# Where the reciprocal roots stand in GpSimd's queue of gathers, and where VectorE scales by them, in a gathering mixture-of-experts stage

## The chip, the cores and the metric

The kernel runs on one core of a Trainium2 chip. The metric is the device time of one execution in microseconds. A core has TensorE (PE in the rows; PEld is its weight load), VectorE (DVE), ScalarE (ACT), GpSimd (POOL), SyncE (SP) and 16 DMA engines; the engines run their own instruction queues in order and meet at semaphores.

## The reference, cut to what matters

The program is a network of four layers on an image batch of 4 x 64 channels x 48 x 48. Each layer is x = x + conv(norm(x)) followed by tokens t = t + ffn(norm(t)). The part in question is the convolution and the feed-forward part of layer 2:

```python
# L2_conv: a deformable depthwise 3x3 convolution
xp = einsum('bchw,oc->bohw', x, pw_w)
off = einsum('bchw,oc->bohw', xp, off_w) + off_b          # 9 points, (dy, dx) each
sampled = bilinear_gather(xp, y + off_y, x + off_x)       # 4 corners per point
out = einsum('bckhw,ck->bchw', sampled, dw_w)
# L2_ffn: mixture of 8 experts, the two best per token
logits = xf @ gate_w + gate_b
probs = softmax(logits)
top2_vals, top2_idx = top_k(probs, 2)
for e in range(8):
    out += weight[:, e] * (gelu(xf @ W1[e] + b1[e]) @ W2[e] + b2[e])
```

xf is the token after a layer norm: (t - mean) / sqrt(var + 1e-5). The feed-forward part of layer 2 can begin on a token as soon as the convolution has been added to it.

## The kernel before, in words

The tokens X lie as 128 partitions x 72 slots x 64 channels; a slot holds one token of each partition. A chunk is CH = 8 slots, so there are NCH = 9 chunks. `mixture_ffn` computes a feed-forward part; it is called for layers 0, 1 and 2. For layer 2 it is called with `sampling` set (the gathering of the deformable convolution runs inside it) and with `following` set (the layer norm for layer 3 of each finished chunk runs inside it as well). Its tiles are named l2f_. The branches with `sampling` are those that the change touches.

A slot's gather is nine indirect DMAs, one for each of the 3 x 3 points, issued by GpSimd from `Gather.pool`, L1918: 128 rows of 4 x 64 values from a table in DRAM into one of four row buffers (NBUF = 4). GpSimd may issue slot s when slot s - 4 has been read. VectorE then multiplies the rows by the corner weights in place (`weigh` of the sampling, L1936), TensorE sums the four corners by matmuls with the identity (L1968, this is what reads the buffer free), and VectorE multiplies by the taps, sums over points and adds to X (`finish`, L1979 to L1983).

The gathers run two chunks ahead of the experts (AHEAD = 2). In chunk i of the expert loop VectorE handles, for k = 0 to 7, slot 8(i + 2) + k of the gathering and slot 8i + k of the experts (`combine`: multiply TensorE's eight expert outputs by the weights, L1044, and sum them, L1061). The gathering ends with chunk 6 (`sampled_chunks` = 7); chunks 7 and 8 have experts alone.

The expert matmuls of chunk i + 1 need its norm. VectorE takes mean, centre, squares and variance (L976 to L987, and L682, L684 for the norm of layer 3), GpSimd raises the variance to the power -0.5 (`root`, L934, one instruction), and VectorE scales the centred tokens by it (L994, L688) and splits them into a high and a low part (L84, L1002). TensorE turns the parts (`turn`, L1149), ScalarE copies them (`turned`, L1245), TensorE forms the router's logits (`logits`, L1155), VectorE subtracts their maximum (`shift`, L1015 to L1018), ScalarE takes the exponential, VectorE picks the two best (`gate`, L1025 to L1038).

Roots and gathers share GpSimd's queue, in the order in which they are written. VectorE waits for a root at L993. In the kernel before, all of the norm of chunk i + 1 stands at the start of chunk i, ahead of the slots. After the last chunk the stage closes with the norm of layer 3 for the last tokens, and layer 3 begins.

Of the kernel before, what the change touches and what calls it, by code (L numbers as in the profile page):

```python
# [28 lines left out]
S = BY * BX  # L29
# [813 lines left out]
def mixture_ffn(nc, name, X, ident, rev_rank, A, layer, sampling_of=None, points_of=None, table_of=None):  # L843
# [7 lines left out]
    with Stage(nc, name) as st:  # L851
# [65 lines left out]
        @block.gpsimd  # L917
        def _(pool):
            pool.memset(minus_half[:], -0.5).then_inc(s["const"], 1)
            if following:  # L920
                pool.memset(both_var[:, CH:], 1.0).then_inc(s["const"], 1)
            pool.memset(b2[:], 0.0).then_inc(s["zero"], 1)
            pool.memset(two_rows[:], 0.0).then_inc(s["zero"], 1)
            pool.wait_ge(s["zero"], 2)
            pool.memset(two_rows[0:1], 1.0).then_inc(s["const"], 1)
            pool.memset(two_rows[LOW_ROW:LOW_ROW + 1], 1.0).then_inc(s["const"], 1)
            pool.wait_ge(s["const"], CONSTS)
            if points:
                points.pool_start(pool)

            def root(c):
                pool.wait_ge(s["var"], c + 1)
                if following:
                    pool.tensor_tensor(both_rstd[:], both_var[:], minus_half[:], ALU.pow).then_inc(s["rstd"], 1)  # L934
                else:
                    pool.tensor_tensor(rstd, var, minus_half[:, 0:CH], ALU.pow).then_inc(s["rstd"], 1)

            if sampling:
                gather = sampling.gather
                gather.open(pool)  # L940
                gather.pool(pool, range(0, AHEAD * CH + 1))
                for c in range(NORM_AHEAD):
                    root(c)
                gather.pool(pool, range(AHEAD * CH + 1, AHEAD * CH + NBUF - 1))
                for i in range(sampled_chunks - 1):
                    root(i + 1)
                    gather.pool(pool, range((i + AHEAD) * CH + NBUF - 1, (i + AHEAD + 1) * CH + NBUF - 1))
                root(sampled_chunks)
                gather.pool(pool, range((NCH - 1) * CH + NBUF - 1, S))
            else:  # L950
                for c in range(NORM_AHEAD):
                    root(c)
            for i in range(sampled_chunks, NCH):
                if i + NORM_AHEAD < NCH:
                    root(i + NORM_AHEAD)
                if points and i:
                    points.pool(pool, i - 1)
            if points:
                points.pool(pool, NCH - 1)
            if following:  # L960
                for c in range(NCH, NCH + 2):
                    root(c)

        @block.vector
        def _(dve):
# [75 lines left out]
            def combine(i, sample, last_chunk):  # L1041
# [6 lines left out]
                after = dict(zip((0, 1, 2, 3, 5, 6), steps))  # L1048
                next_steps = points.vector(dve, i - 1) if points and i else ()
                next_after = dict(zip((1, 4, 7), next_steps))  # L1050
                for k in range(CH):
                    if sample:

                        r, n = divmod(k, NBUF)
                        sampling.weigh(dve, (i + AHEAD) * ROUNDS + r, n, k, i + AHEAD)
                        if k:
                            r, n = divmod(k - 1, NBUF)
                            sampling.finish(dve, (i + AHEAD) * ROUNDS + r, n)
                    weigh(k)
                    dve.wait_ge(s["y_read"], i * CH + k + 3)  # L1060
                    last = dve.tensor_reduce(mixed[:, k], scaled[:, k % 2].rearrange("p e c -> p c e"), AX, ALU.add)  # L1061
                    if k == 6 and not last_chunk:
                        shift(i + 1)
                    if k in after:
                        after[k]()
                    if k in next_after:
                        next_after[k]()
# [48 lines left out]
            def chunk(i, sample, last_chunk=False):  # L1116
                if following and i:
                    dve.wait_ge(s["added"], 2 * i)
                    following.norm.centre(dve, i - 1)
                if sampling and not last_chunk:  # L1120
                    norm(i + NORM_AHEAD, False)
                elif following:
                    follow(i - 1)
                combine(i, sample, last_chunk)
                if not last_chunk:
# [15 lines left out]
        def _(pe):  # L1141
# [53 lines left out]
                    mm = pe.matmul(ps_y[k % 2][:, e], hidden[:, e, k * P:(k + 1) * P], w2[:, e], start=False, stop=(e == E_N - 1))  # L1195
                mm.then_inc(s["y"], 1)

            TURN_LATE = 2 if NT_BUF == 1 else 1
            HIDDEN_AT = (range(0, 2), range(2, 4), range(4, 6), range(6, 8)) if points else (range(0, 3), range(3, 6), range(6, 8), ())
            LOGITS_AT = {3: range(0, 2), 4: range(2, 4), 5: range(4, 6), 6: range(6, 8)}  # L1200

            def chunk(i, sample, last_chunk=False):

                for k in range(CH):
# [11 lines left out]
                            points.project(pe, 2 * (i - 2) + k // 3)  # L1216
                    if last_chunk:
                        continue
                    if k == 1:
                        pe.wait_ge(s["logits_read"], i + 1)  # L1220
                        turn(i + 1, 0)
                    if k == TURN_LATE:
# [19 lines left out]
        def _(act):  # L1242
# [26 lines left out]
            def chunk(i, stage):  # L1269
# [3 lines left out]
                for e in range(E_N):  # L1273
                    gelu(i, 1, e)
                    if points and i >= 2 and e == E_N // 2 - 2:
                        points.copy_turned(act, m)
                    if e == E_N // 2 - 1:
                        act.wait_ge(s["turned"], (i + 1) * 2 + 1)
                        turned(0)
                act.wait_ge(s["turned"], (i + 1) * 2 + 2)  # L1280
# [1249 lines left out]
```

## Time and profile before

| | us |
|---|---|
| median of 3 runs | 3823.83 |
| lowest and highest | 3823.52, 3824.07 |
| the profiled execution, its own time | 3821.71 |
| span of the profile | 3819.8 |
| mean granted TensorE clock over the span | 0.756 |

The profile is of one execution. Its rows give times in us from the start of the span; a tile's buffer number is left out of its name. The gathering stage of layer 2 is the stretch from 1686 us, where the first gather is issued, to 2642 us, where the last scaling for layer 3 runs.

### The profile page before, as it was taken

Reading aid. Unit: us, or ns where it says so; the run is one execution under the profiler, and the core shown is the slowest. Engines: PE = TensorE matmul, PEld = TensorE weight load, DVE = VectorE, ACT = ScalarE, POOL = GpSimd, SP = SyncE. Lnnn points to the kernel's source line nnn. Section 1 sums busy time; section 2 is a strip of 40 time slices with the busy share of each in tenths; the row PEclk is TensorE's granted clock in tenths of the full one; section 3 lists DMA queues with packets and bytes.
Section 4 is the critical chain, followed back from the end, with each engine's and each line's share of the span. In section 5 each row is a group of like instructions: output and inputs, shape, how many; then the busy total and the mean of one; then the engine's idle time right before and its main releaser. Section 6 shows DMA issues by size and latency. Waiting matters only on the chain. (4 is left out here: it accounts for less than half of the span.)

```text
span 3819.8 us, 35587 instructions
## 1 busy us (share of the span) xinstructions
PE 2427.2 (64%) x13568; PEld 1869.6 (49%) x13568; DVE 2332.8 (61%) x2895; ACT 809.5 (21%) x1347; POOL 1692.2 (44%) x1499
## 2 busy tenths in 40 slices
PE   2868996980666889925566666686922455444541
PEld 2757995980233579912344444465312344334441
DVE  5982887120799678844466666673054666666656
ACT  1241553002233145400111111112100111111110
POOL 2000002000788511127777777741027777777730
PEclk7986998995889989957788888886965555555555
DMA  1000000005000011123333343331013333333321
GB/s 28 1 1 10 1 1 11 1 10 62 8 0 0 1 37 34 42 73 105 94 100 108 108 118 108 108 87 28 0 54 105 100 102 102 102 102 101 102 57 25
DMA packets 129052, 213.77 MB, mean 56 GB/s; under 512 B 47102, under 2 KB 83350, under 8 KB 128135
## 3 DMA queue, kind: packets, MB, share of 16 engines
q0 software_dynamic: 62208, 169.95, 15.4%
q1 hardware_dynamic: 66695, 41.81, 5.1%
q8 instruction: 96, 1.57, 0.2%
q14 instruction: 53, 0.43, 0.0%
HBM read 184.97 MB, written 26.69 MB: 55 GB/s over the span
## 5 line engine op out<-in xcount | busy, mean ns | idle before, releaser
L1918 POOL DMA_INDIRECT l3g_rows<-l_table,l_index x648 | 627.4, 968 | 196.8 <-issue 195.3
L1918 POOL DMA_INDIRECT l2f_rows<-l_table,l_index x648 | 624.9, 964 | 201.2 <-issue 192.5
L1968 PE MATMUL l2f_ps_sampled<-l2f_rows,ident 128*128 128x512 f32 (+1 forms) x1152 | 378.5, 486 | 218.2 <-DVE l2f_rows L1936 152.1
L1648 POOL TENSOR_TENSOR l1w_point<-l1w_hat_x,l1w_hat_a 128x1296 f32<-128x1296 f32 x100 | 291.6, 2952 | 350.7 <-ACT l1w_hat_x L1609 233.9
L1968 PEld LDWEIGHTS l2f_ps_sampled<-l2f_rows,ident 128*128 128x128 f32 x1152 | 199.9, 209 | 396.8 <-DVE l2f_rows L1936 224.6
L1693 PE MATMUL l1w_ps_acc<-l1w_part,ident 128*128 128x384 f32 x600 | 230.2, 527 | 206.6 <-DVE l1w_part L1668 206.6
L1942 DVE TENSOR_REDUCE l3g_sampled<-l3g_rows 128x576 f32<-128x2304 f32 x72 | 293.3, 4074 | 2.5
L1693 PEld LDWEIGHTS l1w_ps_acc<-l1w_part,ident 128*128 128x128 f32 x600 | 113.2, 201 | 323.5 <-DVE l1w_part L1668 234.8
L1936 DVE TENSOR_TENSOR l2f_rows<-l2f_rows,l2f_ps_near_weight 128x2304 f32<-128x2304 f32 x72 | 183.4, 2547 | 108.5 <-DMA l2f_rows<-l_table,l_index 108.5
L2215 PE MATMUL l3g_ps_turn<-ident,l3g_sampled 128*128 128x128 f32 (+1 forms) x360 | 93.0, 422 | 225.8 <-DVE l3g_sampled L1942 225.8
L2223 PE MATMUL l3g_ps_out<-l_taps_w,l3g_sampled_t 128*128 128x64 f32 (+1 forms) x720 | 182.2, 424 | 61.2 <-ACT l3g_sampled_t L2261 61.2
L1936 DVE TENSOR_TENSOR l3g_rows<-l3g_rows,l3g_ps_near_weight 128x2304 f32<-128x2304 f32 x72 | 183.4, 2547 | 51.3 <-DMA l3g_rows<-l_table,l_index 51.3
L2223 PEld LDWEIGHTS l3g_ps_out<-l_taps_w,l3g_sampled_t 128*128 128x128 f32 (+1 forms) x720 | 160.5, 317 | 101.4 <-ACT l3g_sampled_t L2261 81.2
L1253 ACT ACTIVATE l2f_hidden<-l2f_ps_hidden,l2f_b_t 128x512 f32<-128x512 f32 x144 | 93.5, 685 | 452.5 <-PE l2f_ps_hidden L1186 452.2
L1668 DVE TENSOR_TENSOR l1w_part<-l1w_v_halo,l1w_ps_share 128x1152 f32<-128x1152 f32 x100 | 135.3, 1353 | 75.1 <-DMA l1w_v_halo<-v_image 71.4
L2215 PEld LDWEIGHTS l3g_ps_turn<-ident,l3g_sampled 128*128 128x128 f32 (+1 forms) x360 | 62.6, 208 | 237.0 <-DVE l3g_sampled L1942 164.1
L1195 PEld LDWEIGHTS l2f_ps_expert<-l2f_w,l2f_hidden 128*128 128x128 f32 x1152 | 153.6, 207 | 3.8
L1679 DVE TENSOR_REDUCE l1w_ps_share<-l1w_point 128x144 f32<-128x1296 f32 x100 | 150.3, 1503 | 0.0
L1195 PE MATMUL l2f_ps_expert<-l2f_w,l2f_hidden 128*128 128x64 f32 x1152 | 149.2, 287 | 0.0
L2228 PE MATMUL l3g_ps_turn<-ident,l3g_parts 128*128 128x128 f32 x72 | 17.7, 428 | 203.5 <-DVE l3g_parts L2321 203.5
L1195 PEld LDWEIGHTS l1f_ps_expert<-l1f_w,l1f_hidden 128*128 128x128 f32 x1152 | 139.7, 191 | 5.6
L1195 PEld LDWEIGHTS l0f_ps_expert<-l0f_w,l0f_hidden 128*128 128x128 f32 x1152 | 139.9, 192 | 3.8
(533 smaller groups left out, 5142.7 us busy)
## 6 DMA issues: line engine op xcount, KB each, us to landing
l2f_rows<-l_table,l_index POOLq DMA_INDIRECT x648, 2.8
l3g_rows<-l_table,l_index POOLq DMA_INDIRECT x648
l_table<-l2x_xp SPq DMA_DIRECT2D x24, 320.0 KB
l_table<-late_xn SPq DMA_DIRECT2D x24, 320.0 KB
l1w_v_halo<-v_image SPq DMA_DIRECT2D x16, 320.0 KB
l_table<-l1f_next_zeros SPq DMA_DIRECT2D x4, 648.0 KB
load_x_channels<-in_x SPq DMA_DIRECT2D x4, 576.0 KB
v_image<-l1a_v SPq DMA_DIRECT2D x16, 144.0 KB
```

What stands on the lines that cost most here:

```text
L1195: mm = pe.matmul(ps_y[k % 2][:, e], hidden[:, e, k * P:(k + 1) * P], w2[:, e], start=False, stop=(e == E_N - 1))
L1253: act.activation(hidden[:, e, half * BANK:(half + 1) * BANK], ps_h[e % NH_BUF][:], ACT.Gelu, bias=b1_t[:, e:e + 1])\
L1648: pool.tensor_tensor(point[n % 2][:], hat_x[e][:], hat_a[(q * N + d) % 2][:], ALU.mult).then_inc(s["point"], 1)
L1668: dve.tensor_tensor(part[n % 2][:].rearrange("p (i m c) -> p i m c", i=QR, c=HD), v_h[:, q * QR + d:(q + 1) * QR + d, e * HEADS:(e + BX) * ...
L1679: dve.tensor_reduce(share[:, n % 2 * QS * HEADS:(n % 2 + 1) * QS * HEADS], point[n % 2][:].rearrange("p s (h k) -> p (s h) k", k=K2), AX, ...
L1693: mm = pe.matmul(acc[:, i, 0:BX * C], ident[:], part[n % 2][:, i * BX * C:(i + 1) * BX * C], start=(m == 0), stop=(m == NSTEP - 1))
L1918: pool.indirect_dma_start(out=self.rows[s % NBUF][:, k], out_offset=None, in_=self.table, in_offset=bass.IndirectOffsetOnAxis(ap=self.inde ...
L1936: dve.tensor_tensor(rows, rows, w.unsqueeze(2).to_broadcast([P, K2 * CORNERS, C]), ALU.mult).then_inc(self.weighed, 1)
L1942: return dve.tensor_reduce(self.sampled[n % 2][:], self.rows[n][:].rearrange("p k (r c) -> p k c r", c=C), AX, ALU.add)\
L1968: mm = pe.matmul(out, self.ident[:], self.gather.rows[n][:, points, q * C:(q + 1) * C], start=(q == 0), stop=(q == CORNERS - 1))
L2215: mm = pe.transpose(ps_t[k % 2][0:cols.stop - cols.start, m * P:(m + 1) * P], v[:, cols], ident[:])
L2223: mm = pe.matmul(ps_o[k % 2][:, 0:C], vt[k % 2][rows, m], taps_w[rows, m], start=(m == 0), stop=(m == NPAIR - 1))
```

## The change

It moves work within the layer 2 stage and leaves out or adds no instruction of the computation.

- GpSimd: root(0) follows the gathers of slots 0 to 17 (before: 0 to 16), and root(i) for i = 1 to 7 follows slot 8(i + 1) + 1 (before: slot 8(i + 1) + 2). With i = 1 that is slot 17 again.
- VectorE: the statistics of chunk i + 1 stay at the start of chunk i; the scaling and splitting move behind slot k = 1 of the chunk. The shift moves from behind slot 6 to behind slot 7.
- TensorE: the two turns move from k = 1 and 2 to k = 2 and 3, the logits from four groups of two slots at k = 3 to 6 to groups of 2, 3 and 3 at k = 4 to 6.
- ScalarE: the copy of the first turned half stands behind eight Gelus, not four.

```diff
-                gather.pool(pool, range(0, AHEAD * CH + 1))
-                for c in range(NORM_AHEAD):
-                    root(c)
-                gather.pool(pool, range(AHEAD * CH + 1, AHEAD * CH + NBUF - 1))
-                for i in range(sampled_chunks - 1):
-                    root(i + 1)
-                    gather.pool(pool, range((i + AHEAD) * CH + NBUF - 1, (i + AHEAD + 1) * CH + NBUF - 1))
-                root(sampled_chunks)
-                gather.pool(pool, range((NCH - 1) * CH + NBUF - 1, S))
+                gather.pool(pool, range(0, AHEAD * CH + 2))
+                root(0)
+                for i in range(1, sampled_chunks + 1):
+                    root(i)
+                    gather.pool(pool, range((i + AHEAD - 1) * CH + 2, min((i + AHEAD) * CH + 2, S)))
...
+                if sampling and not last_chunk:
+                    *stats, rescale, split_again = norm_steps(i + NORM_AHEAD, False)
+                    for step in stats:
+                        step()
+                    after = {1: lambda: (rescale(), split_again())}
...
-                    if k == 6 and not last_chunk:
+                    if k == (7 if sampling else 6) and not last_chunk:
                         shift(i + 1)
...
-                if sampling and not last_chunk:
-                    norm(i + NORM_AHEAD, False)
-                elif following:
+                if following and last_chunk:
                     follow(i - 1)
...
-            TURN_LATE = 2 if NT_BUF == 1 else 1
+            TURN_AT, TURN_LATE = (2, 3) if sampling else (1, 1)
...
-            LOGITS_AT = {3: range(0, 2), 4: range(2, 4), 5: range(4, 6), 6: range(6, 8)}
+            LOGITS_AT = {4: range(0, 2), 5: range(2, 5), 6: range(5, 8)} if sampling else \
+                {3: range(0, 2), 4: range(2, 4), 5: range(4, 6), 6: range(6, 8)}
...
-                    if k == 1:
+                    if k == TURN_AT:
                         pe.wait_ge(s["logits_read"], i + 1)
                         turn(i + 1, 0)
...
-                    if e == E_N // 2 - 1:
+                    if e == (E_N if sampling else E_N // 2) - 1:
                         act.wait_ge(s["turned"], (i + 1) * 2 + 1)
                         turned(0)
```

GpSimd's queue around the first roots, before the change. The first row is slot 15 (row buffer 3), each DMA row is the nine gathers of one slot, and L934 is a root.

```order
L1918 DMA l2f_rows3<-l2_table,l2_index 128x256 x9
L1918 DMA l2f_rows0<-l2_table,l2_index 128x256 x9
L934 TENSOR_TENSOR l2f_rstd<-l2f_var,l2f_minus_half 128x16
L1918 DMA l2f_rows1<-l2_table,l2_index 128x256 x9
L1918 DMA l2f_rows2<-l2_table,l2_index 128x256 x9
L934 TENSOR_TENSOR l2f_rstd<-l2f_var,l2f_minus_half 128x16
L1918 DMA l2f_rows3<-l2_table,l2_index 128x256 x9
```

The same place after the change, again from slot 15.

```order
L1918 DMA l2f_rows3<-l2_table,l2_index 128x256 x9
L1918 DMA l2f_rows0<-l2_table,l2_index 128x256 x9
L1918 DMA l2f_rows1<-l2_table,l2_index 128x256 x9
L934 TENSOR_TENSOR l2f_rstd<-l2f_var,l2f_minus_half 128x16 x2
L1918 DMA l2f_rows2<-l2_table,l2_index 128x256 x9
L1918 DMA l2f_rows3<-l2_table,l2_index 128x256 x9
```

Slot 17 (buffer 1) has moved ahead of the first root, and the second root has moved ahead of slot 18 (buffer 2), so that the first two roots stand next to each other. All later roots move ahead of one slot.

VectorE's queue at the start of chunk 1, before the change, from the end of the variance of the layer 3 norm on (L684).

```order
L684 TENSOR_SCALAR l2f_var<-l2f_var 128x8
L994 TENSOR_TENSOR l2f_xn<-l2f_xn,l2f_rstd 128x512
L688 TENSOR_TENSOR late_xn<-late_xn,l2f_rstd 128x512
L84 TENSOR_SCALAR l2f_parts<-l2f_xn 128x8x64
L1002 TENSOR_TENSOR l2f_parts<-l2f_xn,l2f_parts 128x8x64
L1936 TENSOR_TENSOR l2f_rows<-l2f_rows,l2f_ps_near_weight 128x2304
L1044 TENSOR_TENSOR l2f_scaled<-l2f_ps_expert,l2f_weight 128x512
L1061 TENSOR_REDUCE l2f_mixed<-l2f_scaled 128x64
L1936 TENSOR_TENSOR l2f_rows<-l2f_rows,l2f_ps_near_weight 128x2304
```

The same place after the change. The line numbers are those of the changed kernel: L990 and L998 were L994 and L1002, L1040 and L1062 were L1044 and L1061.

```order
L684 TENSOR_SCALAR l2f_var<-l2f_var 128x8
L1936 TENSOR_TENSOR l2f_rows<-l2f_rows,l2f_ps_near_weight 128x2304
L1040 TENSOR_TENSOR l2f_scaled<-l2f_ps_expert,l2f_weight 128x512
L1062 TENSOR_REDUCE l2f_mixed<-l2f_scaled 128x64
...
L1062 TENSOR_REDUCE l2f_mixed<-l2f_scaled 128x64
L990 TENSOR_TENSOR l2f_xn<-l2f_xn,l2f_rstd 128x512
L688 TENSOR_TENSOR late_xn<-late_xn,l2f_rstd 128x512
L84 TENSOR_SCALAR l2f_parts<-l2f_xn 128x8x64
L998 TENSOR_TENSOR l2f_parts<-l2f_xn,l2f_parts 128x8x64
```

The four instructions of scaling and splitting have moved behind the weighing and the expert sums of slots 0 and 1 of the chunk.

## Rows read from the trace of the kernel before

**Rows 1.** The page's costliest groups: the second of them. Busy us, mean ns | idle, its cause.

```profile
L1918 POOL DMA_INDIRECT l2f_rows<-l_table,l_index x648 | 624.9, 964 | 201.2 <-issue 192.5
```

**Rows 2.** Busy time of each engine in two stretches, granted clock, DMA share, GB/s.

```profile
core 0: us, PE busy (x) PEld busy (x) DVE busy (x) ACT busy (x) POOL busy (x), PEclk, DMA share, GB/s
2020.00:2080.00 60.00, 59.02 (x312) 41.65 (x310) 46.27 (x60) 11.33 (x18) 44.86 (x47) 1.00 0.36 104
2200.00:2300.00 100.00, 66.99 (x321) 45.38 (x322) 69.20 (x90) 15.20 (x23) 76.84 (x78) 0.82 0.42 121
```

**Rows 3.** GpSimd's waits from 1683 to 2660: us in total, times, longest.

```profile
POOL l2f_rows L1918 <- issue: 192.5, 635, 0.3
...
POOL l2f_rows L1918 <- PE l2f_ps_sampled L1968: 7.7, 12, 1.3
```

**Rows 4.** VectorE's waits in the stage: the longest in total, same columns.

```profile
DVE l2f_xn L994 <- POOL l2f_rstd L934: 111.2, 9, 16.3
```

**Rows 5.** GpSimd's timeline around the first two roots: start, duration, instruction, idle before.

```profile
1877.50 0.95 POOL L1918 DMA_INDIRECT l2f_rows<-l_table,l_index  x1 [0.30 <-issue]
1885.10 2.93 POOL L934 TENSOR_TENSOR l2f_rstd<-l2f_var,l2f_minus_half 128x16 f32<-128x16 f32 x1 [6.66 <-DVEq L990]
1888.23 1.43 POOL L1918 DMA_INDIRECT l2f_rows<-l_table,l_index  x1 [0.20 <-issue]
...
1899.94 0.94 POOL L1918 DMA_INDIRECT l2f_rows<-l_table,l_index  x1 [0.30 <-issue]
...
1910.35 0.95 POOL L1918 DMA_INDIRECT l2f_rows<-l_table,l_index  x1 [0.30 <-issue]
1911.32 2.94 POOL L934 TENSOR_TENSOR l2f_rstd<-l2f_var,l2f_minus_half 128x16 f32<-128x16 f32 x1
1914.45 1.42 POOL L1918 DMA_INDIRECT l2f_rows<-l_table,l_index  x1 [0.19 <-issue]
```

**Rows 6.** VectorE's timeline there: variance of chunk 0, scaling, variance of chunk 1.

```profile
1884.79 0.17 DVE L987 TENSOR_SCALAR l2f_var<-l2f_var 128x8 f32<-128x8 f32 x1
1888.07 0.69 DVE L994 TENSOR_TENSOR l2f_xn<-l2f_xn,l2f_rstd 128x512 f32<-128x512 f32 x1 [3.11 <-POOL l2f_rstd L934]
...
1905.72 0.17 DVE L987 TENSOR_SCALAR l2f_var<-l2f_var 128x8 f32<-128x8 f32 x1
```

**Rows 7.** GpSimd's timeline: its longest wait for a row buffer, and the last gather.

```profile
2117.78 0.95 POOL L1918 DMA_INDIRECT l2f_rows<-l_table,l_index  x1 [1.32 <-PE l2f_ps_sampled L1968]
...
2540.61 0.95 POOL L1918 DMA_INDIRECT l2f_rows<-l_table,l_index  x1 [0.30 <-issue]
```

**Rows 8.** Variance on VectorE, and last gather of slots 25 and 49 on GpSimd.

```profile
1992.68 0.19 DVE L684 TENSOR_SCALAR l2f_var<-l2f_var 128x8 f32<-128x8 f32 x1
...
2278.74 0.17 DVE L684 TENSOR_SCALAR l2f_var<-l2f_var 128x8 f32<-128x8 f32 x1
...
1993.92 0.95 POOL L1918 DMA_INDIRECT l2f_rows<-l_table,l_index  x1 [0.31 <-issue]
...
2278.70 0.95 POOL L1918 DMA_INDIRECT l2f_rows<-l_table,l_index  x1 [0.30 <-issue]
```

**Rows 9.** VectorE's timeline: shift and last slot of chunk 6, scaling in chunk 7.

```profile
2541.48 0.21 DVE L1015 TENSOR_TENSOR l2f_prob<-l2f_ps_turn,l2f_gate_b 128x64 f32<-128x64 f32 x1
...
2542.09 0.22 DVE L1018 TENSOR_TENSOR l2f_prob<-l2f_prob,l2f_top 128x64 f32<-128x64 f32 x1
2543.52 2.56 DVE L1936 TENSOR_TENSOR l2f_rows<-l2f_rows,l2f_ps_near_weight 128x2304 f32<-128x2304 f32 x1 [1.21 <-DMA l2f_rows<-l_table,l_index]
...
2565.97 0.69 DVE L994 TENSOR_TENSOR l2f_xn<-l2f_xn,l2f_rstd 128x512 f32<-128x512 f32 x1 [3.11 <-POOL l2f_rstd L934]
```

**Rows 10.** TensorE's timeline in chunk 7, around the first turn.

```profile
2569.18 0.99 PE L1149 MATMUL l2f_ps_turn<-ident,l2f_parts 128*128 128x128 f32 x4
2569.89 0.52 PE L1193 MATMUL l2f_ps_expert<-l2f_b_parts,l2f_two_rows 128*128 128x512 f32 x1
```

## The prediction

> **What bounds the kernel now.** I began with the page's list of costliest groups, where GpSimd's gathers of the second layer (tile l2f_rows, 648 of them) are the second entry: 624.9 us busy at 964 ns each [rows 1]. The table of stretches then tells which engine is full in that stage. In 100 us in its middle TensorE is busy 67.0, VectorE 69.2 and GpSimd 76.8 [rows 2]; by busy time nobody is full. The list of GpSimd's waits corrects that: 192.5 us of its idle time are 635 pauses of 0.3 us marked "issue", in which it waits for nothing [rows 3]. A gather thus occupies the queue for 0.95 + 0.30 = 1.25 us, a slot of nine gathers for 11.25 us, and 72 slots for 810 us. The pauses ahead of gathers in which a row buffer has not yet been read by TensorE come to 7.7 us. GpSimd's queue is the bound of this stage, and whatever holds it up shows in the end time; what it hides is free.
>
> VectorE's list looks more alarming: 111.2 us of waiting for rstd, up to 16.3 us at a time [rows 4]. But VectorE is not the bound: after each of those waits it catches up and, in the last slot of the chunk, waits for rows to land (1.21 us before the last slot of all) [rows 9]. Taking such a wait away pays only through what GpSimd waits for.
>
> **The change part by part.** *1. Start, where root(0) and root(1) now stand side by side.* Before: slot 16 ends at 1877.50 + 0.95 = 1878.45, root(0) waits 6.66 us for its variance, runs 1885.10 to 1888.03; slots 17 and 18 follow, root(1) starts at 1911.32 without a wait, slot 19 at 1914.45 [rows 5]. VectorE's side: scaling of chunk 0 starts 0.04 us after root(0); the variance of chunk 1 is ready at 1905.89, 17.82 us after that start, since router logits, shift, gate and statistics lie between [rows 6]. The 22 us of gathers between the roots cover this chain completely.
>
> After: slot 17 fills the 6.66 us. It starts at 1878.75 and lasts 11.36 us, as slot 18 did beside the same statistics (1899.94 to 1911.30) [rows 5]. Root(0) runs 1890.13 to 1893.06, scaling starts at 1893.10, and the variance of chunk 1 is there at 1893.10 + 17.82 = 1910.92. Root(1) stands directly behind root(0), so GpSimd has nothing to do from 1893.06 to 1911.06 (0.14 us from variance to root, as for root(0)): **18.0 us idle** in place of 6.7. Root(1) ends at 1914.00, slot 18 starts at 1914.20 and slot 19 at 1925.91 (11.71 us as for slot 17). That is 11.5 us later than 1914.45. Everything behind the waiting root, all of slots 18 to 71 and the later roots, moves by this. **Term 1: +11.5.** Bounds: +10.8 if neither statistics nor scaling lengthen any gather, +12.0 if both do.
>
> *2. Row buffers.* Before, VectorE stands at the scaling until root is through, so the first slot of a chunk is weighed late, TensorE reads it late, and GpSimd waits when it wants the buffer again, once per chunk and at most 1.32 us [rows 7]. Twelve such waits sum to 7.7 us; twelve ordinary pauses of 0.3 would be 3.6, so 4.1 are real loss [rows 3]. After, the slot is weighed before VectorE waits for root, and its buffer is free well before its turn four slots later. **Term 2: -4.1**; bounds 0 and -4.1.
>
> *3. The later roots, one slot earlier.* Root(2) stood behind slot 26; now it stands behind slot 25, which ends at 1994.87, and the variance was ready at 1992.87: 2.0 us to spare [rows 8]. Four more of the six later chunks have 2.0; for chunk 5 it is 2278.91 against 2279.65, only 0.74. The shift (three instructions, 0.83 us: 2541.48 to 2542.31) is moved from slot 6, where it ended before a landing wait, to slot 7, where the variance stands behind it [rows 9]. With 0.14 us to get to GpSimd, 1.0 us remains in five chunks and 0.23 is missing in one. **Term 3: +0.3**, bounds 0 and +6.0 (1 us in each of six). The exponential that the gate needs runs on ScalarE beside VectorE's addition to X, which stands between shift and gate, so I put it at nothing. The scaling itself: rstd is ready 2.93 + 0.04 us behind slot 25, while VectorE still has to await that slot's landing, weigh it (2.56 us [rows 9]) and finish the slot before it, so its wait disappears; nothing in GpSimd's queue depends on when the scaling runs. SP's table writes wait for the scaling and come somewhat later; nothing in this stage reads them.
>
> *4. The tail.* In chunk 6 and chunk 7 nothing hides the shift behind the last slot: 2 x 0.83 = 1.7. VectorE's wait of 3.11 us for rstd at 2565.97 goes, but TensorE did not wait for that result: its turn at 2569.18 follows a matmul without idle time. What goes there is the turn itself, 0.71 us on TensorE's path, put back later [rows 9, 10]. Between 0 and 0.71 I take 0.35. **Term 4: +1.3**, bounds +0.9 and +1.7. The turns, logits and copies that move within TensorE and ScalarE cost nothing elsewhere: both engines have idle time in every slot once the rows come at GpSimd's pace.
>
> *A row and a rule.* The first gather behind each root takes 1.43 us instead of 0.95 [rows 5], 0.48 longer, while VectorE's scaling starts just before it [rows 6]. The Trainium skill (SBUF — State Buffer, Who interferes with whom) says that a VectorE instruction with two SBUF inputs blocks a GpSimd instruction that reads SBUF until it has finished. By that rule the 0.48 us goes along with the scaling to a gather in the middle of a slot, the sum stays at what the rows give, and the second rival below loses ground; were the 0.48 us GpSimd's own cost of going from arithmetic to gathers, it would stay behind each root, and only term 1 would move, within its bounds.
>
> **Sum.** +11.5 - 4.1 + 0.3 + 1.3 = **+9.0 us**. The profiled execution took 3821.71 us (span 3819.8), so it would take 3830.7. The median of the runs, 3823.83, lies 2.1 above it; on that basis I predict **3832.8 us**. About 0.2%, or 7.6 us, is what a measurement of this kernel can tell from no change.
>
> **The rivals.** *Roots wait in every chunk.* If the variance comes 2 us later than worked out (TensorE lagging in the evenly paced slots), the spare 1.0 us turns into a wait of 1 us in each of six chunks: +9.0 + 6.0, 3838.8. For it: the small margin, and TensorE's granted clock, which is 0.82 in the mean over 100 us and so in part at its lower level of 1.2 GHz. Against: while TensorE is busy 59.0 us out of 60 the clock is 1.00, 2.4 GHz, so it does not lag for long [rows 2]. Chance 0.13.
>
> *The delay is too small to see.* If the 0.48 us behind a root came from the scaling and the moved scaling fell between gathers, seven times 0.48 = 3.4 us would return: +5.6, 3829.4. For it: the constant 1.43. Against: two scaling instructions of 0.69 us in a row cover at least one start in a rhythm of 1.25 us. Chance 0.17.
>
> *Faster: the two roots need no pause.* If the variance of chunk 1 were ready when root(0) ends, slot 19 would start near 1908, 6.5 us earlier than now, and the sum would be -6.5 - 4.1 + 0.3 + 1.3 = -9.0, 3814.8. It decides at 1893.1: the variance would have to be there by then and not at 1910.9. For it: the gain in the row buffers is real and root(0)'s wait of 6.66 us is filled. Against: the chain of 17.82 us starts only after root(0). Chance 0.04.
>
> **How the numbers follow.** My forecast has 0.66, with 3830 to 3836 as its own range; about 0.12 of it lies below +7.6. Slower by over 0.2%: 0.66 - 0.12 + 0.13 = 0.67. Within: 0.12 + 0.17 = 0.29. Faster: 0.04. The range 3828 to 3839 takes in the two neighbouring rivals and leaves out the fast one and the tails.
>
> **What would show it.** Right: GpSimd's second root waits about 18 us for VectorE and slot 18 starts near 1914; no gather from slot 19 on waits for TensorE over 0.3 us; the roots behind slots 25, 33, 41, 57 and 65 start 0.02 us behind a gather; the last gather ends near 2549, 7.7 us later than 2541.56 [rows 7]; VectorE no longer waits 16 us for rstd; and from the last gather to the end it takes 1.3 us longer. Wrong: a root wait well below 18 us, roots that wait 1 us and more in most chunks (term 3), or a stage end that does not follow the last gather.

## The result, and the profile after

| | before | after |
|---|---|---|
| median of 20 runs, us | 3824.14 | 3817.31 |
| lowest to highest | 3822.77 to 3829.23 | 3810.70 to 3821.23 |
| profiled execution: own time, span | 3821.71, 3819.8 | 3818.27, 3816.3 |

The ratio after to before is 0.998 (95%: 0.9974 to 0.9986). The change makes the kernel about 0.2% faster, by 6.8 us; I had predicted 9 us slower, and the time lies below my whole range. A second measurement of the same two kernels (e4 below) has 5.2 us and a ratio of 0.9989 (0.998 to 0.9998).

**The start** went as worked out. GpSimd's timeline around the first two roots, after (start, duration, instruction, idle before), answers to [rows 5]:

```profile
1887.49 0.95 POOL L1918 DMA_INDIRECT l2f_rows<-l_table,l_index  x1 [0.30 <-issue]
1888.50 2.93 POOL L934 TENSOR_TENSOR l2f_rstd<-l2f_var,l2f_minus_half 128x16 f32<-128x16 f32 x1
1909.43 2.90 POOL L934 TENSOR_TENSOR l2f_rstd<-l2f_var,l2f_minus_half 128x16 f32<-128x16 f32 x1 [18.00 <-DVEq L986]
1912.51 1.03 POOL L1918 DMA_INDIRECT l2f_rows<-l_table,l_index  x1 [0.18 <-issue]
...
1923.85 0.95 POOL L1918 DMA_INDIRECT l2f_rows<-l_table,l_index  x1 [0.30 <-issue]
```

The pause between the roots is 18.00 us. Slot 19 starts at 1923.85. **The middle** is faster than I had it. From the page, and from GpSimd's waits from 1683 to 2660, as [rows 1] and [rows 3]:

```profile
L1918 POOL DMA_INDIRECT l2f_rows<-l_table,l_index x648 | 617.9, 954 | 197.2 <-issue 189.6
```

```profile
POOL l2f_rows L1918 <- issue: 189.6, 625, 0.3
...
POOL l2f_rstd L934 <- DVEq L986: 40.3, 2, 22.3
...
POOL l2f_rows L1918 <- PE l2f_ps_sampled L1968: 6.7, 22, 0.3
```

The gathers themselves last 7.0 us less (617.9 against 624.9); the waits for row buffers are now ordinary pauses, 0.3 us at most. The last gather ends at 2541.68, 0.12 us from where it ended before, although everything from slot 18 on began late. Counted from the start of slot 1, which in this profile came 1.4 us earlier than before, it ends 1.5 us later.

**The tail** brings the rest. Busy time by stretch and granted clock, at the same times in both kernels: the start of chunk 6, then the idle gap ahead of chunk 8 and chunk 8 itself. Before:

```profile
core 0: us, PE busy (x) PEld busy (x) DVE busy (x) ACT busy (x) POOL busy (x), PEclk, DMA share, GB/s
2466.60:2491.60 25.00, 3.30 (x5) 1.45 (x6) 8.45 (x12) 0.99 (x2) 19.92 (x19) 0.50 0.44 124
2591.60:2601.60 10.00, 2.13 (x12) 1.60 (x11) 7.04 (x23) 3.10 (x4) 1.49 (x1) 0.78 0.00 0
2601.60:2611.60 10.00, 10.00 (x38) 8.58 (x37) 4.06 (x5) 2.83 (x5) 1.41 (x1) 0.50 0.30 79
2611.60:2626.60 15.00, 15.00 (x64) 14.23 (x64) 5.71 (x7) 1.38 (x2) 0.00 (x0) 0.50 0.01 1
```

After:

```profile
2466.60:2491.60 25.00, 20.04 (x84) 12.79 (x85) 20.12 (x22) 6.00 (x10) 19.96 (x18) 0.78 0.44 122
2591.60:2601.60 10.00, 5.20 (x40) 4.60 (x39) 7.25 (x24) 1.95 (x3) 0.00 (x0) 0.94 0.00 0
2601.60:2611.60 10.00, 6.06 (x22) 5.57 (x23) 5.36 (x10) 3.97 (x6) 2.89 (x1) 0.50 0.24 65
2611.60:2626.60 15.00, 15.00 (x110) 13.69 (x108) 9.35 (x11) 3.22 (x5) 0.00 (x0) 0.92 0.04 10
```

In the last row TensorE is busy 15 us out of 15 in both kernels, but at 0.50 (1.2 GHz) it does 64 matmuls and at 0.92 it does 110. The last root, which closes the stage, shows the price. GpSimd's timeline, before and then after:

```profile
2639.53 2.90 POOL L934 TENSOR_TENSOR l2f_rstd<-l2f_var,l2f_minus_half 128x16 f32<-128x16 f32 x1 [36.52 <-DVE l2f_var L684]
```

```profile
2632.60 2.90 POOL L934 TENSOR_TENSOR l2f_rstd<-l2f_var,l2f_minus_half 128x16 f32<-128x16 f32 x1 [25.21 <-DVE l2f_var L684]
```

Chunk 8 takes 11.3 us less (25.21 of idle against 36.52); chunk 7 took 3.4 more in this profile, and chunk 6's end 0.9. Behind the stage some 3 us are lost again: VectorE's wait for l3g_ps_y at the end of layer 3 is 11.62 us, before 8.04, with TensorE at 0.50 there. In a second profile of each kernel (e4 and e5 below) this wait is alike, 8.04 and 8.03, so I count the loss as chance.

### The profile page after: what moved, and what is told of

Its sections match the earlier page's. It is cut to its first block and busy times, and to the rows that moved or that the text cites. A ratio compares the mean times of both kernels' runs of the same rounds, so it can differ in the third digit from the quotient of the medians.

```text
span 3816.3 us, 35587 instructions
## 1 busy us (share of the span) xinstructions
PE 2486.0 (65%) x13568; PEld 1899.2 (50%) x13568; DVE 2332.5 (61%) x2895; ACT 809.5 (21%) x1347; POOL 1685.5 (44%) x1499
## 5 line engine op out<-in xcount | busy, mean ns | idle before, releaser
L1918 POOL DMA_INDIRECT l2f_rows<-l_table,l_index x648 | 617.9, 954 | 197.2 <-issue 189.6
L1968 PE MATMUL l2f_ps_sampled<-l2f_rows,ident 128*128 128x512 f32 (+1 forms) x1152 | 417.5, 523 | 179.0 <-DVEq L1980 146.1
L1968 PEld LDWEIGHTS l2f_ps_sampled<-l2f_rows,ident 128*128 128x128 f32 x1152 | 214.5, 222 | 385.9 <-issue 199.3
L1194 PEld LDWEIGHTS l2f_ps_expert<-l2f_w,l2f_hidden 128*128 128x128 f32 x1152 | 145.4, 198 | 3.7
L1194 PE MATMUL l2f_ps_expert<-l2f_w,l2f_hidden 128*128 128x64 f32 x1152 | 141.3, 278 | 0.0
```

Source lines behind the costliest of these rows:

```text
L1918: pool.indirect_dma_start(out=self.rows[s % NBUF][:, k], out_offset=None, in_=self.table, in_offset=bass.IndirectOffsetOnAxis(ap=self.inde ...
L1968: mm = pe.matmul(out, self.ident[:], self.gather.rows[n][:, points, q * C:(q + 1) * C], start=(q == 0), stop=(q == CORNERS - 1))
```

## The experiments

"Tail" is the time from the end of the last gather to the start of the last root, "gathers" from the start of slot 1 to the end of slot 71, both in us from the run's profile. Every run had the kernel before beside it on the same chip; its medians there were 3818.97 to 3826.2. The expectations weigh two theories: by "gathers" the gain lies in GpSimd's queue, by "clock" it lies behind the last gather, in TensorE's granted clock.

| run | gathers | tail | median | ratio to before (95%) |
|---|---|---|---|---|
| before, first profile | 842.8 | 98.0 | 3824.14 | |
| after, first profile | 844.3 | 90.9 | 3817.31 | 0.998 (0.9974 to 0.9986) |
| e1, e11 GpSimd's order alone | 848.2, 848.7 | 86.6, 89.2 | 3820.43, 3821.84 | 1.0007 (0.9998 to 1.0016), 1.0 (0.9991 to 1.001) |
| e2 all but GpSimd's order | 836.1 | 87.6 | 3806.37 | 0.9968 (0.9955 to 0.998) |
| e3 root(1) behind slot 19 | 830.9 | 88.4 | 3799.92 | 0.9953 (0.9939 to 0.9967) |
| e4 after again | 845.7 | 87.6 | 3815.04 | 0.9989 (0.998 to 0.9998) |
| e5 before again | 839.3 | 97.8 | 3819.32 | 1.0002 (0.9993 to 1.0011) |
| e6 before, 11 matmuls in the gaps | 840.4 | 97.7 | 3820.49 | 1.0002 (0.9994 to 1.0011) |
| e7 after, 11 matmuls in the gaps | 844.7 | 88.8 | 3813.66 | 0.9989 (0.998 to 0.9999) |
| e8 e3 with 11 in the gaps | 830.0 | 90.5 | 3801.0 | 0.9957 (0.9942 to 0.9972) |
| e9, e12 after, chunk 6 busy | 845.6, 847.0 | 87.6, 90.5 | 3816.03, 3818.5 | 0.9983 (0.9975 to 0.9992), 0.9981 (0.9972 to 0.999) |
| e10 before, root(7) a slot earlier | 840.7 | 89.4 | 3812.84 | 0.9982 (0.9971 to 0.9993) |
| e13 before, stall filled | 841.9 | 89.6 | 3814.95 | 0.9984 (0.9974 to 0.9994) |
| e14 after, root(7) behind slot 67 | 845.7 | 90.8 | 3814.7 | 0.9989 (0.9978 to 0.9999) |
| e15 before, gaps closed | 840.9 | 85.5 | 3808.68 | 0.9974 (0.9964 to 0.9983) |
| e16 e3, gaps closed | 830.4 | 81.3 | 3793.74 | 0.993 (0.9911 to 0.9949) |
| e17 after, root(7) behind slot 68 | 845.4 | 109.6 | 3838.14 | 1.0041 (1.0027 to 1.0055) |

**The two halves of the change.** e1 puts GpSimd's new order into the kernel before (the diff's first piece alone); e2 is the changed kernel with GpSimd's old order.

> The kernel before with GpSimd's new order alone: root(0) behind slot 17, root(1) directly behind it, the later roots one slot earlier. VectorE still scales at the start of a chunk, ahead of the slots; shift, turns, logits and copies stand where they stood before. Theory 'gathers': the gain of the change lies in GpSimd's queue and comes from VectorE's scaling having left the place just behind the roots. Then this kernel has the pause of 18 us and still a first gather of 1.43 us behind each root; the waits for row buffers shrink, as VectorE stands at the scaling for a slot less: last gather 7 to 11 us later than before, 3829 to 3835 us in all. Theory 'clock': GpSimd's savings only pay for the pause, and the time was gained behind the last gather, where TensorE's granted clock rose to 1.00 in chunk 8 by the chance of the new spacing. Then this kernel's last gather may lie anywhere from 0 to 7 us later, and its time moves with the clock in chunks 7 and 8: from 101.6 us behind the last gather (clock 0.50 in chunk 8) to about 90 (1.00).

> The changed kernel with GpSimd's order of before: root(0) behind slot 16, root(1) behind slot 18, the later roots behind slot 8(i+1)+2. VectorE scales behind its slot k = 1, and shift, turns, logits and copies stand as in the changed kernel. Theory 'gathers': no pause of 18 us (root(0) waits 6.7 us as before), no wait for row buffers, the first gather behind a root 1.0 us: from slot 19 to slot 71 the 9 us that the changed kernel gained stay, the 11 us lost at the start do not arise, so the last gather ends 8 to 10 us earlier than before and the kernel takes 3807 to 3813 us. Theory 'clock': the same stage up to the last gather, but the time behind it is not bound to these edits: 94 to 102 us, and the whole 3807 to 3818.

e1 is as fast as before: with the pause, its gathers take 7 to 8 us longer than the mean of the two profiles of before, and a tail about 10 us shorter pays for it. Its profile was of its fastest execution, so the kernel was profiled again as e11, which has the same tail within 3 us and a clock of 0.84 in 10 us of chunk 8 (2618.23 to 2628.23):

> GpSimd's new order alone, once more, since its first profile was at the lower end of its times. Theory 'what TensorE did ahead': the last gather again about 847 to 849 us behind the start of slot 1, the last root 86 to 89 us behind it. Rival: its tail has two outcomes, and this profile shows 97 us with chunk 8 at 0.50.

e1 and e11 together leave no difference to before. e2 takes 3806 us: the gain without the pause. It also tells what lengthens the gather behind a root. GpSimd and VectorE in e2 at root(2), where VectorE has waited for the root:

```profile
2005.95 1.43 POOL L1922 DMA_INDIRECT l2f_rows<-l_table,l_index  x1 [0.19 <-issue]
```

```profile
2005.79 0.69 DVE L994 TENSOR_TENSOR l2f_xn<-l2f_xn,l2f_rstd 128x512 f32<-128x512 f32 x1 [1.66 <-POOL l2f_rstd L934]
```

And in the changed kernel, first behind the same root, then at slot 66, where the moved scaling starts just ahead of a gather:

```profile
2005.71 1.02 POOL L1918 DMA_INDIRECT l2f_rows<-l_table,l_index  x1 [0.18 <-issue]
...
2483.62 1.46 POOL L1918 DMA_INDIRECT l2f_rows<-l_table,l_index  x1 [0.30 <-issue]
```

```profile
2483.58 0.68 DVE L990 TENSOR_TENSOR l2f_xn<-l2f_xn,l2f_rstd 128x512 f32<-128x512 f32 x1
2484.30 0.69 DVE L688 TENSOR_TENSOR late_xn<-late_xn,l2f_rstd 128x512 f32<-128x512 f32 x1
```

The 0.4 to 0.5 us belong to the scaling, not to GpSimd's step from a root to gathers: a gather that starts while a scaling runs is longer by somewhat less than what is left of that one scaling. At slot 66 the first scaling has 0.64 us left (it ends at 2484.26) and the gather takes 0.51 more; in e2 0.53 are left and it takes 0.48 more. The second scaling need not follow: slot 19 in [rows 5] took 1.42 beside one alone, as L688 first runs at 2009.9.

The statistics do the same; the prediction had that in the bounds of term 1 alone. GpSimd and VectorE in chunk 6, before and then after:

```profile
2462.97 0.69 DVE L672 TENSOR_TENSOR late_xn<-X,l2f_next_total 128x512 f32<-128x512 f32 x1
2463.25 1.24 POOL L1918 DMA_INDIRECT l2f_rows<-l_table,l_index  x1 [0.31 <-issue]
...
2464.52 0.69 DVE L980 TENSOR_TENSOR l2f_xn<-X,l2f_total 128x512 f32<-128x512 f32 x1
2464.80 1.24 POOL L1918 DMA_INDIRECT l2f_rows<-l_table,l_index  x1 [0.30 <-issue]
```

```profile
2464.82 0.69 DVE L672 TENSOR_TENSOR late_xn<-X,l2f_next_total 128x512 f32<-128x512 f32 x1
2465.38 0.95 POOL L1918 DMA_INDIRECT l2f_rows<-l_table,l_index  x1 [0.30 <-issue]
...
2466.36 0.69 DVE L976 TENSOR_TENSOR l2f_xn<-X,l2f_total 128x512 f32<-128x512 f32 x1
2466.64 1.24 POOL L1918 DMA_INDIRECT l2f_rows<-l_table,l_index  x1 [0.30 <-issue]
```

Before, both centrings (L672 and L980) have 0.41 us left when a gather starts, and each costs it 0.29. After, L672 is nearly through at the start of a gather (0.13 left), and only the other costs. It is alike in all six chunks whose statistics come behind slot 19.

**The pause.** e3 changes one place of the changed kernel:

```diff
                 root(0)
-                for i in range(1, sampled_chunks + 1):
+                gather.pool(pool, range(AHEAD * CH + 2, AHEAD * CH + 4))
+                root(1)
+                gather.pool(pool, range(AHEAD * CH + 4, (AHEAD + 1) * CH + 2))
+                for i in range(2, sampled_chunks + 1):
```

> The changed kernel with root(1) behind slot 19 instead of directly behind root(0); nothing else moved. Theory 'gathers' (GpSimd's queue sets the end of the stage, so its pause of 18 us is paid in full): slots 18 and 19 fill the pause, slot 20 starts 17 to 18 us earlier than in the changed kernel, the last gather ends 17 us earlier, and the kernel takes 3800 us give or take 4. Rival 'the pause is covered': VectorE or TensorE would have held the queue up anyway between slot 20 and slot 71, and only 0 to 6 us come back: 3811 to 3817. Theory 'clock': 17 us earlier at the last gather, and 88 to 102 us behind it: 3796 to 3808.

```profile
1913.09 2.94 POOL L934 TENSOR_TENSOR l2f_rstd<-l2f_var,l2f_minus_half 128x16 f32<-128x16 f32 x1
1917.47 1.02 POOL L1921 DMA_INDIRECT l2f_rows<-l_table,l_index  x1 [1.44 <-PE l2f_ps_sampled L1971]
```

The second root no longer waits; slot 20 waits 1.44 us for its row buffer. The gathers shrink by 13.4 us against the first profile of the changed kernel and 14.8 against the second, and the medians differ by 15.1 (3815.04 beside it): most of the pause of 18.00 us was paid.

**Is the tail chance?** Both kernels again, with no edit:

> The changed kernel once more, to see which of its times return in a second profile. Theory 'gathers': the last gather ends again within 1 us of 2541.7, the first gather behind a root takes 1.0 us and the time behind the last gather is 93 to 96 us. Theory 'clock': up to the last gather the same within 2 us, but TensorE's granted clock in the stretch of chunks 7 and 8 differs from the first profile, and the time behind the last gather with it, by 3 us or more. The time 3810 to 3821 us.

> The kernel before once more. Theory 'clock': chunk 8 at 1.2 GHz from beginning to end, as in the first profile of before, is one of two outcomes of this code; a second profile may show 1.00 in it and then has its last root about 11 us nearer to the last gather (88 against 98.0 us). Theory 'gathers': the profile repeats the first one, 98 us, and the last gather ends within 2 us of 842.8 us behind the start of slot 1. Time 3813 to 3829 us, ratio 1.

The tails return: 97.8 us before, 87.6 after. Theory "clock" had allowed for a second outcome in the kernel before; e5 does not show it, nor does e6 (97.7). (e4's chunk 7 is 3.2 us shorter than in the first profile of after, 34.43 against 37.59 us of idle ahead of its root; that much does vary.)

**What decides the clock in chunk 8?** First guess: TensorE's idle gap of 7 to 8 us ahead of chunks 7 and 8, where it waits for ScalarE behind the exponential. e6 and e7 (and e8, which is e3 so treated) put matmuls there that nobody reads:

```diff
+                            if sampling and not sample and k == 0 and e == 2:
+                                for _ in range(11):
+                                    pe.matmul(sampling.gather.near_weight[:], w1_high[:, 0].bitcast(F32R),
+                                              w1_low[:, 0:4].rearrange("p e h -> p (e h)").bitcast(F32R), start=True, stop=True)
                             up(i if half else i + 1, half, e)
```

> The kernel before with 11 matmuls of 128x512, which nobody reads, on TensorE in each of chunks 7 and 8, at the place where it stood idle for 7 to 8 us until ScalarE was through with the exponential. Theory 'clock': TensorE no longer falls idle there, its clock stays at or returns soon to 1.00 in chunk 8, the last root starts 86 to 90 us behind the last gather in place of 98, and the median falls by 4 to 9 us against before: 3811 to 3816 where before shows 3820. Rival 'the tail is not set by the clock': TensorE has more to do, nothing is gained, 3820 to 3827.

> The changed kernel with the same 22 matmuls. Theory 'clock': its tail is already mostly at 1.00 (last root 87.6 to 90.9 us behind the last gather in two profiles), so little is left to gain, 0 to 3 us: 3811 to 3815; and against the filled kernel before it is no faster, within 3 us, as up to the last gather the two kernels need the same time to 1 or 3 us. Theory 'gathers': what the change gained does not hang on the tail, so the filled changed kernel stays 5 us or more below the filled kernel before.

> The changed kernel with root(1) behind slot 19, and the same 22 matmuls. Theory 'clock': 0 to 3 us below the kernel without the matmuls, 3797 to 3801. If the matmuls delay the chunks instead: 3800 to 3806.

Nothing moved. But 11 such matmuls last 2.5 us, and a gap of 5.3 us remained in e6: the fill was too small to try the guess. Second guess: TensorE's catching up at full clock in chunk 6 of the kernel before. e9 and e12 give the changed kernel as much work there (three extra first passes of the corner sums, in slots 67 to 70 and 66 to 71):

```diff
...
+            for _ in range(extra if k == 0 else 0):
+                pe.matmul(out, self.ident[:], self.gather.rows[n][:, points, 0:C], start=True, stop=True)
             for q in range(CORNERS):
```

> The changed kernel with three more matmuls of 128x512 (some 3 us at the full clock), overwritten by the real ones behind them, ahead of the corner sums in each of slots 67 to 70, so that TensorE is busy nearly without a break in the 45 us ahead of the last gather, as it is in the kernel before. Theory 'what TensorE did ahead' (chunk 8 runs at 1.2 GHz in the kernel before because TensorE had caught up there in one stretch at full clock): chunk 8 falls to 0.50, the last root starts 95 to 98 us behind the last gather in place of 87.6 to 90.9, the median rises by 5 to 9 us to 3820 to 3824. Rival 'order within the tail' (the new places of scaling, turns and copies in chunks 7 and 8 keep the clock): chunk 8 stays at 1.00 after its start, 88 to 92 us, 3815 to 3818.

> The changed kernel with the three extra matmuls in each of slots 66 to 71, where the run before had them in 67 to 70 and its clock in chunk 8 did not fall. Now TensorE should be busy at the full clock up to some 10 us behind the last gather, as in the kernel before; the extra work ahead of slot 71's corner sums delays the tail by itself by up to 3 us. Theory 'what TensorE did ahead', in the form that the earlier run did too little: chunk 8 at 0.50, the last root 97 to 101 us behind the last gather, 3823 to 3828. Rival 'it is not TensorE's work ahead': chunk 8 returns to 1.00, 88 to 94 us, 3815 to 3820.

In the 70 us from 2482.40 e12 has TensorE busy for 65.2 us at a clock of 1.00, and chunk 8 still returns to its full clock: tails of 87.6 and 90.5. The guess falls. e10 goes the other way and moves one root of the kernel before:

```diff
+                    early = 1 if i == sampled_chunks - 2 else 0
-                    gather.pool(pool, range((i + AHEAD) * CH + NBUF - 1, (i + AHEAD + 1) * CH + NBUF - 1))
+                    gather.pool(pool, range((i + AHEAD) * CH + NBUF - 1, (i + AHEAD + 1) * CH + NBUF - 1 - early))
                 root(sampled_chunks)
-                gather.pool(pool, range((NCH - 1) * CH + NBUF - 1, S))
+                gather.pool(pool, range((NCH - 1) * CH + NBUF - 2, S))
```

> The kernel before with root(7) alone one slot earlier, behind slot 65 instead of 66; all else as before, the order of VectorE, TensorE and ScalarE in the tail too. Theory 'what TensorE did ahead': VectorE stands at the scaling of chunk 7 for a slot less, TensorE has no stall of 16 us in chunk 6 and nothing to catch up, chunk 8 returns to 1.00 and the last root starts 86 to 89 us behind the last gather in place of 97.8: 3808 to 3813 where before shows 3819. Rival 'order within the tail': chunk 8 stays at 0.50, 97 to 98 us, 3817 to 3820.

This one step makes the kernel before as fast as the changed one, with the old order of VectorE, TensorE and ScalarE throughout. What went with the old place of root(7) is a stall of TensorE in chunk 6, which waits for slot 64 to be weighed while VectorE stands at the scaling. Either half of the change shortens it: this wait is 9.77 us in e1, 3.15 in e2 and 3.00 in the changed kernel. TensorE's timeline, before and then e10:

```profile
2489.29 7.30 PE L1968 MATMUL l2f_ps_sampled<-l2f_rows,ident 128*128 128x512 f32 x16 [21.70 <-DVE l2f_rows L1936]
```

```profile
2476.24 6.14 PE L1969 MATMUL l2f_ps_sampled<-l2f_rows,ident 128*128 128x512 f32 x16 [10.35 <-DVE l2f_rows L1937]
```

e13 leaves the old order as it is and fills the stall with matmuls into the bank of the corner sums, whose results nobody reads (fill is set for slot 64 alone):

```diff
...
+        if fill:
+            pe.wait_ge(self.sum_read, slot + 1)
+            for _ in range(75):
+                pe.matmul(self.ps[:, 0:BANK], fill[0], fill[1], start=True, stop=True)
         pe.wait_ge(self.gather.weighed, slot + 1)
```

> The kernel before with 75 matmuls of 128x512 that nobody reads, some 17 us at the full clock, in the stall of 21.7 us in which TensorE waits for slot 64 in chunk 6. Theory 'the stall': with no stall TensorE's clock does not fall there, and chunk 8 returns to 1.00 as in all kernels without the stall: last root 86 to 90 us behind the last gather, 8 to 11 us faster than before. Rival 'something else': chunk 8 stays at 0.50, 97 to 99 us, and the time that of before or up to 3 us above.

```profile
2463.20:2488.20 25.00, 21.51 (x81) 16.79 (x82) 8.42 (x12) 1.83 (x3) 19.89 (x19) 0.89 0.42 116
...
2598.20:2608.20 10.00, 9.98 (x36) 8.56 (x36) 4.06 (x5) 3.29 (x5) 1.87 (x1) 0.50 0.30 79
2608.20:2623.20 15.00, 13.77 (x97) 12.97 (x96) 9.80 (x12) 1.37 (x2) 0.00 (x0) 0.87 0.00 1
```

With the stall filled (first row: busy 21.5 us in place of 3.3) and nothing else touched, chunk 8 returns from 0.50 to 0.87 (last row), and the kernel is 5.6 us faster, less than the 8 to 11 that I expected.

The other way round, e14 and e17 lengthen TensorE's wait in the changed kernel by moving its root(7) alone, by two slots and by three:

```diff
...
+                    late = 2 if i == sampled_chunks - 1 else 0   # e17: 3
-                    gather.pool(pool, range((i + AHEAD - 1) * CH + 2, min((i + AHEAD) * CH + 2, S)))
+                    gather.pool(pool, range((i + AHEAD - 1) * CH + 2, (i + AHEAD) * CH + 2 + late))
...
```

> The changed kernel with root(7) two slots later, behind slot 67, so that VectorE stands at the scaling in chunk 6 for about 14 us more, and TensorE stalls and catches up as in the kernel before. Theory 'the stall': chunk 8 at 0.50, last root 96 to 99 us behind the last gather, 3821 to 3825 where the changed kernel has 3815 to 3817. Rival 'something else': chunk 8 returns to 1.00, 88 to 92 us, 3814 to 3818.

> The changed kernel with root(7) three slots later, behind slot 68. VectorE stands at the scaling for about 19 us more than a slot's work, and TensorE with it; GpSimd waits some 2 to 6 us for the row buffer of slot 66, so the last gather comes that much later. Theory 'the stall is enough': chunk 8 stays at 0.50, last root 96 to 99 us behind the last gather, 3822 to 3830. Rival 'the order in the tail has a part': chunk 8 returns to 1.00, 88 to 92 us, 3815 to 3822.

e14's wait came to 7.96 us only, so it says little. e17's is 20.10, and chunk 7 pays for it:

```profile
2510.78 1.08 PE L1151 MATMUL l2f_ps_turn<-ident,l2f_parts 128*128 128x128 f32 x4 [20.10 <-DVE l2f_parts L1001]
```

```profile
2592.70:2602.70 10.00, 10.00 (x36) 8.08 (x34) 2.43 (x3) 3.90 (x6) 0.00 (x0) 0.50 0.01 2
2602.70:2612.70 10.00, 10.00 (x43) 9.42 (x42) 1.75 (x2) 2.75 (x4) 0.00 (x0) 0.50 0.00 0
```

Busy 10 us out of 10, at 0.50, in chunk 7. The kernel is 16 us slower than before, where the changed kernel is 5 to 7 us faster. The place was not the one I expected: chunk 8 returned to its full clock, and it was chunk 7 that lost it. So in this profile a stall of 20 us put in takes the clock away, as one taken out gave it back, but the place is not explained. Not all of the 16 us is clock, as chunk 6 too ends 5.5 us later (first root of the tail 27.76 us behind the last gather, 22.31 and 22.23 in the changed kernel). Last, the gaps closed in full: the edit of e6 with 32 and 36 matmuls in place of 11 in the kernel before, and with 24 and 38 in e3:

> The kernel before with 32 and 36 matmuls of 128x512 that nobody reads, 7.4 and 8.3 us at the full clock, ahead of the place where TensorE stands idle for 7.0 us in chunk 7 and 7.9 us in chunk 8. Theory 'idle gap': with the gaps closed the clock stays at 1.00 through both chunks; chunk 7 saves the 4 to 5 us that its first 9 us at 0.50 cost, chunk 8 some 14 (33 us at 0.50): last root 79 to 84 us behind the last gather, 3800 to 3806 where before shows 3819. Rival 'the clock falls by something else': chunk 8 stays at 0.50, 97 to 100 us, 3818 to 3823.

> The changed kernel with root(1) behind slot 19, and 24 and 38 matmuls that nobody reads in the gaps of chunks 7 and 8 (5.3 and 8.7 us). Theory 'idle gap': both chunks at 1.00, the last root 80 to 84 us behind the last gather in place of 88.4: 3791 to 3796. Rival: the clock falls all the same, 3799 to 3802.

```profile
2592.20:2602.20 10.00, 10.00 (x58) 8.74 (x58) 7.73 (x24) 1.77 (x4) 0.00 (x0) 1.00 0.01 2
2602.20:2612.20 10.00, 9.69 (x60) 8.26 (x60) 6.00 (x9) 5.85 (x9) 2.89 (x1) 1.00 0.30 79
```

These two rows are e15's, the gap and the first 10 us of chunk 8: the clock stays at 1.00. So in chunk 8 it took both: with the gap and no stall (e13) the clock returned, with the stall and no gap (e15) it held. e15's tail is 85.5, less of a gain than I expected: chunk 7 did not get shorter (36.60 us of idle ahead of its root, 33.98 in e5). There TensorE waited 2.40 us for the turn's parts, and from 2570 to 2577 the clock was down all the same (0.51). e16 is the fastest version, 3793.74 us, ratio 0.993 (0.9911 to 0.9949).

## Why the prediction was wrong

The sum against two profiles of each kernel (first and e5; first and e4), means. The medians moved by 6.8 and 5.2 us, so this sum leaves 0.5 to 2 us open.

| step | predicted | measured |
|---|---|---|
| 1, start of slot 19 behind slot 1 | +11.5 (10.8 to 12.0) | +11.2 |
| 2 and 3, slot 19 to the end of slot 71 | -3.8 | -7.3 |
| 4, tail | +1.3 (0.9 to 1.7) | -8.6 |
| sum | +9.0 | -4.7 |

- **Term 1** was right, in mechanism (18.00 us of idle) and size.
- **Term 2** was right in kind: no gather waits over 0.3 us. Its size, 4.1, was that of one profile; in e5 the same excess over ordinary pauses is 1.4 (5.0 us in 12 waits).
- **Term 3** was right in that no wait took shape: the later roots start 0.01 to 0.03 us behind a gather, so 0 in place of 0.3.
- **The 0.48 us behind a root** is the first step that failed. I took it to stay, and gave its going a chance of 0.17 as a rival. It belongs to the scaling, as e2 shows. I counted the gathers of over 1.0 us from slot 19 on, each by what it takes over 0.95. Those at the scaling or first behind a root come to 3.4 us in both profiles of before, and to 1.3 and 2.3 in those of after, where 3 and 7 gathers still meet the moved scaling, most of them late in it. The argument that two scalings in a row must cover a start missed that only what is left of the one that runs counts. The Trainium skill (SBUF — State Buffer, Who interferes with whom) has the VectorE instruction with two SBUF inputs hold up a GpSimd instruction that reads SBUF until it is done; the rows of e2 and of slot 66 agree. That the sum would stay by that rule was my reading, and it did not hold.
- **The statistics** had no term behind slot 19 at all, and bring as much or more: 3.7 us in both profiles of before (12 gathers), 1.7 in both of after (6 gathers). In e2, with GpSimd's old order, they are at about 1.7 too, so VectorE's new order is enough for it. With term 2 this makes 6 of the 7.3 us; the rest is spread over ordinary gathers.
- **Term 4** is the step that turned the sign. Of its own pieces one can be seen: the first root of the tail comes 0.8 us later (21.44 and 21.45 us behind the last gather, after 22.31 and 22.23), as the exposed shift was costed at 0.83 for each chunk. The others cannot be told from what the clock does. What I left out is TensorE's clock. I read the granted clock in the gathering stage only and took chunk 8's as given; it was at 1.2 GHz for all of the chunk, 33 us, in the very profile that I worked from. I also wrote that VectorE's wait of 16.3 us for rstd was worth nothing except through GpSimd. That wait stalled TensorE, and the last such stall cost the clock two chunks later: by e10 and e13 it is worth 8.1 and 5.6 us.

The remaining rivals: roots that wait in every chunk did not come. "Two roots need no pause" gave 3814.8, near the measured time, but by luck: its reason did not hold, as the pause was there in full.

## What to carry to other kernels

Before a wait of a side engine is costed at nothing, look at TensorE's granted clock in the stage behind it: here a stall that nobody on the path waited for was paid for two chunks later, at half the clock. Where one queue paces a stage, put work that it must wait for behind other work of that queue (root(1) behind slot 19: 15 us), and look at which instructions of another engine run when the queue's own start, all of them and not only those that the change moves. Two or three profiles of the same code tell which part of a difference of 0.2% returns.

## What the runs showed of the hardware

Unbroken work did not always bring TensorE's clock back. In chunk 8 of before TensorE worked for 33 us without a break at 0.50; in chunk 7 of the same profile, behind a gap of 6.97 us, it came back (0.86 in the mean over 2561.60 to 2591.60). Five of the 19 profiles have a stall of TensorE of 20 us and more in chunk 6: 21.6 to 21.7 us in before, e5, e6 and e15, 20.10 in e17. In before, e5 and e6 chunk 8 then stayed at 0.50, in e17 chunk 7, and in e15, where the gaps were closed, neither did. In the 14 others no wait of TensorE in chunk 6 is over 10.35 us, and the clock was at 1.00 for part of both chunks. The Trainium skill (TensorE: Matmul & The Clock Gate, Part 1: The HAM clock gate) says that activity releases the throttle; the rows of e13 and e15 agree, those of chunk 8 in before do not, and the measurement decides. Why a stall that lies a chunk or two back still counts, why it did its harm in chunk 8 of before and in chunk 7 of e17, and why in chunk 8 it did none without the gap, stays open: no run here tells it apart.
